# Stores cut at row 112, and the first loads in halves on two queues

### Which function is being tuned?

```python
x = concatenate([input[:, o:o + 369] for o in (0, 3, 6)], axis=-1)   # cut so that 369 steps are left
h = einsum('btd,od->bto', x, W) + b                                  # token layer
h = h + attn(layernorm(h))      # Wi, causal conv of 4 taps, Wg, scan over time, Wo
h = h + ffn(layernorm(h))       # binarized w1, gelu, binarized w2
```

### What does the change do?

Every store of 123 rows becomes two, of rows 0 to 111 and 112 to 122. For the last sequence ScalarE issues the second one of each tile. At the start, x(0) comes as two halves on SyncE's queue, and the first third of the token weights as two halves on ScalarE's queue. VectorE makes the high part of that third (ScalarE did before), ScalarE rounds x(0) in halves, and TensorE takes the products with the low part of x third by third. The parameter operations of VectorE and one ScalarE exponential move behind this. The warm-up has 10 matmuls instead of 11.

```diff
+OUT_ROWS = (slice(0, 112), slice(112, TT))
-WARM_UP = 11
+WARM_UP = 10
...
 @block.sync
             def store(n, p):
                 need(sp_eng, out_ready, n + 1)
-                sp_eng.dma_start(out[n], outb[0:TT, p]).then_inc(out_stored[p], 16)
+                for rows in OUT_ROWS:
+                    sp_eng.dma_start(out[n][rows], outb[rows, p]).then_inc(out_stored[p], 16)
 
             def store_tiles(n, p, tiles):
                 for t in tiles:
                     sp_eng.wait_ge(tile_ready, t + 1)
-                    sp_eng.dma_start(out[n][:, t], outb[0:TT, p, t]).then_inc(out_stored[p], 16)
-
-            load(0, 0)
-            for k in range(NTOK):
+                    rows = OUT_ROWS[0]
+                    sp_eng.dma_start(out[n][rows, t], outb[rows, p, t]).then_inc(out_stored[p], 16)
+
+            sp_eng.dma_start(x_raw[:, 0, 0], xT[0][:, 0]).then_inc(in_xa, 16)
+            sp_eng.dma_start(x_raw[:, 0, 1], xT[0][:, 1]).then_inc(in_x[0], 16)
+            for k in range(1, NTOK):
...
 @block.scalar
+            for k in range(KX):
+                cols = slice(k * DIM, (k + 1) * DIM)
+                act.dma_start(flat_decay[:, cols], wtokT[:, cols]).then_inc(in_tok0[k], 16)
             act.dma_start(par[:, :], params).then_inc(in_par, 16)
-            act.wait_ge(sp_step, 2)
-            act.activation(sp[:, 2], sp[:, 1], ACT.Exp, scale=-1.0).then_inc(sp_exp, 1)
+            act.preload_act_table_set("natural_log_exp_and_others")
...
-            x_part(0, 0)
-            for k in range(NTOK):
+            act.wait_ge(in_xa, 16)
+            act.activation(x_h[:, 0], x_raw[:, 0, 0], ACT.Copy).then_inc(x0_hi, 1)
+            act.wait_ge(in_x[0], 16)
+            act.activation(x_h[:, 1], x_raw[:, 0, 1], ACT.Copy).then_inc(x_hi, 1)
+            for k in range(1, NTOK):
                 js = slice(k * NJ // NTOK, (k + 1) * NJ // NTOK)
                 hi_part(tok_wh[:, js], tok_raw[:, js], in_tok[k])
+            act.wait_ge(sp_step, 2)
+            act.activation(sp[:, 2], sp[:, 1], ACT.Exp, scale=-1.0).then_inc(sp_exp, 1)
...
                 if part == 3:
                     ffn_hi(n, part)
+            rows = OUT_ROWS[1]
+            for t in range(NT):
+                act.wait_ge(tile_ready, t + 1)
+                act.dma_start(out[n][rows, t], outb[rows, n % 2, t]).then_inc(out_stored[n % 2], 16)
...
 @block.vector
-            split_x(0, 0)
-            for k in range(NTOK):
+            w0_h, w0_l = tok_wh[:, 0:KX], tok_wl[:, 0:KX]
+            for k in range(KX):
+                dve.wait_ge(in_tok0[k], 16)
+                dve.tensor_copy(w0_h[:, k], tok_raw[:, k]).then_inc(w0_hi, 1)
+                dve.wait_ge((x0_hi, x_hi)[k], 1)
+                dve.tensor_tensor(x_l[:, k], x_raw[:, 0, k], raw(x_h[:, k]),
+                                  ALU.subtract).then_inc((x0_lo, x_split)[k], 1)
+            dve.wait_ge(w0_hi, KX)
+            dve.tensor_tensor(w0_l, tok_raw[:, 0:KX], raw(w0_h), ALU.subtract).then_inc(w_lo, 1)
+            parameters()
+            for k in range(1, NTOK):
                 js = slice(k * NJ // NTOK, (k + 1) * NJ // NTOK)
-                lo_part(k + 1, tok_wl[:, js], tok_raw[:, js], tok_wh[:, js])
+                lo_part(k, tok_wl[:, js], tok_raw[:, js], tok_wh[:, js])
...
 @block.tensor
-                pe.wait_ge(x_hi, 1)
-                for k in range(NTOK):
-                    pe.wait_ge(w_hi, k + 1)
-                    add_all(k, (0,))
-                pe.wait_ge(x_split, 1)
-                for k in range(NTOK):
-                    add_all(k, (2,))
+                for k in range(KX):
+                    pe.wait_ge((x0_hi, x_hi)[k], 1)
+                    pe.wait_ge(w0_hi, k + 1)
+                    add_all([k], (0,))
+                    pe.wait_ge((x0_lo, x_split)[k], 1)
+                    add_all([k], (2,))
+                for k in range(1, NTOK):
+                    pe.wait_ge(w_hi, k)
+                    for which in (0, 2):
+                        add_all(range(k * NJ // NTOK, (k + 1) * NJ // NTOK), (which,))
                 pe.wait_ge(w_lo, NTOK)
```

More of the change, by code:

```diff
@@ L225, in tower @@
         in_x = [sem("in_x0"), sem("in_x1")]
+        in_xa, x0_hi, x0_lo = sem("in_xa"), sem("x0_hi"), sem("x0_lo")
+        in_tok0, w0_hi = [sem("in_first_a"), sem("in_first_b")], sem("w0_hi")
         in_tok = [sem(f"in_tok{k}") for k in range(NTOK)]
@@ L398, in _ @@
             steps(body)
-            sp_eng.wait_ge(out_stored[0], 16 * (NSEQ // 2))
-            sp_eng.wait_ge(out_stored[1], 16 * (NSEQ // 2 - 1 + NT))
+            sp_eng.wait_ge(out_stored[0], 32 * (NSEQ // 2))
+            sp_eng.wait_ge(out_stored[1], 32 * (NSEQ // 2 - 1 + NT))
         @block.gpsimd
@@ L463, in residual @@
                 if not at(n, 0) and not at(n, 1):
-                    pool.wait_ge(out_stored[p], 8 * (n - p))
+                    pool.wait_ge(out_stored[p], 16 * (n - p))
                 add_residual(n, p)
@@ L498, in body @@
                     pool.wait_ge(xn2_ready, 3 * i + NT)
-                    pool.wait_ge(out_stored[p], 8 * (i - p))
+                    pool.wait_ge(out_stored[p], 16 * (i - p))
                     add_residual(i, p)
@@ L545, in wg_low @@
             def wg_low(k):
-                pool.wait_ge(w_hi, NTOK + 3)
+                pool.wait_ge(w_hi, NTOK + 2)
                 pool.tensor_tensor(wg_l[:, k], stage_c[:, k * 2 * HID:(k + 1) * 2 * HID], raw(wg_h[:, k]),
@@ L551, in wi_low @@
             def wi_low(k, part):
-                pool.wait_ge(w_hi, NTOK + 1 + k)
+                pool.wait_ge(w_hi, NTOK + k)
                 cols = slice(part * HID, (part + 1) * HID)
@@ L879, in sp_op, with parameters @@
                 dve.wait_ge(sp_step, step[0])
-            dve.wait_ge(in_par, 16)
             base = par[:, S_BASE:S_BASE + KH]
-            sp_op(dve.tensor_scalar(sp[:, 0], base, -1.0, None, ALU.mult))
-            sp_op(dve.tensor_tensor(sp[:, 1], base, sp[:, 0], ALU.max))
-            sp_op(dve.tensor_scalar(half_bg[:, :], par[:, S_BG:S_BG + 2 * KH], 0.5, None, ALU.mult))
+            def parameters():
+                dve.wait_ge(in_par, 16)
+                sp_op(dve.tensor_scalar(sp[:, 0], base, -1.0, None, ALU.mult))
+                sp_op(dve.tensor_tensor(sp[:, 1], base, sp[:, 0], ALU.max))
+                sp_op(dve.tensor_scalar(half_bg[:, :], par[:, S_BG:S_BG + 2 * KH], 0.5, None, ALU.mult))
             def series(k):
@@ L1177, in _ @@
             xa_low(1, BANK_T1_SECOND)
-            lo_part(NTOK + 4, flat(wo_l), stage_o, flat(wo_h))
+            lo_part(NTOK + 3, flat(wo_l), stage_o, flat(wo_h))
             softplus_end()
@@ L1336, in _ @@
             dve.wait_ge(outb_ready, n + 1)
-            dve.wait_ge(out_stored[p], 16 * (NSEQ // 2 - 1))
+            dve.wait_ge(out_stored[p], 32 * (NSEQ // 2 - 1))
             for t in range(NT):
@@ L1366, in add, with add_all @@
                                          j == 0 and 0 in which, j == NJ - 1 and 1 in which)
-                def add_all(k, which):
+                def add_all(js, which):
                     for t in range(NT):
-                        for j in range(k * NJ // NTOK, (k + 1) * NJ // NTOK):
+                        for j in js:
                             add(t, j, which)
-                pe.wait_ge(x_hi, 1)
-                for k in range(NTOK):
-                    pe.wait_ge(w_hi, k + 1)
-                    add_all(k, (0,))
-                pe.wait_ge(x_split, 1)
-                for k in range(NTOK):
-                    add_all(k, (2,))
+                for k in range(KX):
[8 more added lines that the diff above has]
+                        add_all(range(k * NJ // NTOK, (k + 1) * NJ // NTOK), (which,))
                 pe.wait_ge(w_lo, NTOK)
```

### Where does the old version spend its time?

How to read it: one execution, slowest core, us unless ns; L and a number is a source line. 1 busy time by engine, 2 the same in 40 slices (tenths; PEclk the granted TensorE clock), 3 DMA queues, 4 the chain that set the end, 5 groups by cost and what they waited for, 6 DMA issues and landing times.

```text
span 586.5 us, 10367 instructions
## 1 busy us (share of the span) xinstructions
PE 567.8 (97%) x3920; PEld 562.4 (96%) x3920; DVE 517.2 (88%) x1134; ACT 441.4 (75%) x664; POOL 199.7 (34%) x203
## 2 busy tenths in 40 slices
PE   8999999999999999999999999999999999999991
PEld 8989889999999999999999999999999999999991
DVE  6889898998989899898989989898998989888971
ACT  5788977959697795959779596876959688696840
POOL 0641236062342605234160523516053351403240
PEclk9999999999999999999999999999999999999997
DMA  8610000001010010101001010100101000000001
GB/s 308 240 34 2 0 2 22 32 2 53 1 46 8 14 40 1 53 1 44 11 6 47 1 53 1 42 13 3 51 2 53 1 20 9 6 22 1 2 27 52
DMA packets 6350, 19.43 MB, mean 33 GB/s; under 512 B 630, under 2 KB 999, under 8 KB 5916
## 3 DMA queue, kind: packets, MB, share of 16 engines
q1 hardware_dynamic: 6156, 18.75, 9.9%
q10 hardware_dynamic: 144, 0.02, 0.0%
HBM read 12.71 MB, written 6.05 MB: 32 GB/s over the span
## 4 chain that ended last, share of the span: by engine, by line
PE 82%; DVE 8%; ACT 5%; issue 2%; DMA 1%; POOL 1%; SPq 0%; DVEq 0%; ACTq 0%; POOLq 0%
PE ps L1352 78%; PE ps L1424 3%; DVE uc L1059 2%; DVE state L1108 1%; DVE state L1116 1%; DMA decay<-wtokT 1%; DVE state L1101 1%; ACT g L739 1%; ACT decay L710 1%; DVE g_l L1131 1%; DVE u_l L1083 0%; DVE u_l L1122 0%; ACT u_h L681 0%; ACT g_h L746 0%; ACT beta L723 0%
## 5 line engine op out<-in xcount | busy, mean ns | idle before, releaser
L443 POOL TENSOR_TENSOR v_l<-v,v_h 128x1230 fp32r<-128x1230 f32 x13 | 44.3, 3404 | 199.6 <-ACT v_h L613 199.6
L1352 PE MATMUL ps<-u_h,wg_h 128*128 128x370 f32 x270 | 91.4, 338 | 0.3 <-DVE u_l L1083 0.3
L1352 PE MATMUL ps<-w_sign,g_h 128*123 128x256 f32 x384 | 89.1, 281 | 0.8 <-DVE g_l L1131 0.8
L1352 PE MATMUL ps<-u_l,wg_h 128*128 128x370 f32 x270 | 89.7, 332 | 0.0
L1352 PE MATMUL ps<-u_h,wg_l 128*128 128x370 f32 x270 | 89.4, 331 | 0.0
L1352 PE MATMUL ps<-w_sign,g_l 128*123 128x256 f32 x384 | 89.2, 281 | 0.0
L1352 PE MATMUL ps<-xb_h,w_sign 128*128 128x370 f32 x256 | 86.2, 337 | 1.1 <-DVE xb_l L1094 1.1
L1352 PE MATMUL ps<-xb_l,w_sign 128*128 128x370 f32 x256 | 84.8, 331 | 0.0
L1059 DVE SCALAR_TENSOR_TENSOR uc<-ps,par,uc 128x368 f32<-128x368 f32 (+2 forms) x144 | 77.5, 592 | 1.6 <-ACT uc L662 0.9
L739 ACT ACTIVATE g<-ps,par,alpha 128x369 f32<-128x369 f32 x128 | 75.9, 699 | 2.7 <-PE ps L1352 2.6
L1352 PEld LDWEIGHTS ps<-w_sign,g_h 128*123 128x123 f32 x384 | 69.1, 184 | 1.1 <-ACT gate L670 1.0
(11 more groups left out here) (188 smaller groups left out, 1607.2 us busy)
## 6 DMA issues: line engine op xcount, KB each, us to landing
x_raw<-xT SPq DMA_DIRECT2D x16, 375.0 KB, 8.9
out<-sums SPq DMA_DIRECT2D x15, 369.0 KB
g<-wgT SPq DMA_DIRECT2D x1, 1152.0 KB, 10.2
sums<-w1T SPq DMA_DIRECT2D x1, 1024.0 KB, 12.6
sums<-w1N SPq DMA_DIRECT2D x1, 1024.0 KB, 7.8
decay<-wtokT SPq DMA_DIRECT2D x3, 256.0 KB, 4.4
uc<-wiT SPq DMA_DIRECT2D x1, 768.0 KB, 7.9
uc<-w2T SPq DMA_DIRECT2D x1, 512.0 KB, 4.1
```

The source lines that it names most:

```text
L443: pool.tensor_tensor(v_l[:, :, :, :].rearrange("p j k t -> p (j k t)"), v[:, :, :, :].rearrange("p j k t -> p (j k t)"), raw(v_h[:, :, :, ...
L1352: ins = pe.matmul(acc, a, b, start=(first and k == 0), stop=(last and k == len(pairs) - 1))
```

### How long did it take before?

| what | value |
|---|---|
| time, median of 3 runs | 589.04 us (588.75 to 589.4) |
| profiled execution, its own time | 588.39 us |
| its span | 586.5 us |
| TensorE busy | 567.8 us (97%) |
| VectorE busy | 517.2 us (88%) |
| ScalarE busy | 441.4 us (75%) |
| GpSimd busy | 199.7 us (34%) |
| DMA, HBM read and written | 12.71 MB and 6.05 MB |
| first slice of 14.7 us: DMA engines' mean busy share, rate | 8 tenths, 308 GB/s |
| load of the parameters, 16 KB, issue to landing | 2.7 us |

### What was expected?

TensorE was taken to bound the middle, untouched by the change, so only the two ends move: 589.0 - 8.0 (final stores) - 0.1 (start) = 580.9 us, range 579.6 to 582.6 us.

### Faster or slower?

Change in run time: -1.6%.

| | before | after |
|---|---|---|
| median | 588.89 us (588.6 to 589.4, 4 runs) | 579.6 us (579.42 to 580.07, 4 runs) |
| profiled execution, its own time | 588.39 us | 579.55 us |
| its span | 586.5 us | 577.7 us |
| VectorE's last sum ends | 574.82 us | 574.66 us |
| from there to the end of the span | 11.68 us | 3.04 us |

The ratio is 0.9843, with a 95% interval of 0.9825 to 0.986. The change is faster by 9.3 us, and the predicted range (579.6 to 582.6 us) holds the measured 579.6 with nothing to spare. Of the 8.8 us by which the span is shorter, 8.64 us lie behind VectorE's last sum and 0.16 us ahead of it. TensorE's granted clock is 1.00 (2.4 GHz) up to 574 us in both traces, so the clock has no part in the difference.

What follows compares the result with a forecast made beforehand.

Steps and rivals of the forecast that it cites:

- The end is set by the last small store: Kernel end: last small store issued near 574.9, span ends about 578.4 us, removing about 8 us.
- a landing like that of the 16 KB parameter load: Kernel end: the last small store lands about 2.7 us after its issue, as that load took.
- 0.8 us: Kernel end: time counted from the last store's landing to the span's end, taken as in the kernel before.
- TensorE wins 0.7 us at the start, VectorE gives it no use, count 0.1 us: Start: six early matmuls save TensorE about 0.7 us, but VectorE is the next limit; 0.1 us counted.
- The store rate is set by something the engines share: Kernel end: tail stays, and fuller VectorE delays the start 1 us, giving 590.0 us; chance of slower 0.02.

### Why the time fell by 9.3 us, and where the forecast was right and wrong

**The main cause is the spread of the final stores over the DMA engines.** With the stores cut at row 112 and the start left as it was, the kernel took 579.73 us, against 579.6 us with both parts of the change and 588.9 us with neither. With the new start alone it took 588.71 us, a ratio of 1.0003 (0.9993 to 1.0012). The runs that moved the cut fit one reading: a store is dealt to as many of the 16 DMA engines as the largest number up to 16 that divides its row count.

The tail is the time from VectorE's last sum to the end of the span. The work of the DMA engines in it is the share of SyncE's queue times the window times 16. The small packets, those under 512 B, are counted over all last stores, the first tile's included:

| rows of the larger store | 123 | 111 | 119 | 112 |
|---|---|---|---|---|
| largest divisor up to 16 | 3 | 3 | 7 | 16 |
| engine work in the tail, us of one engine | 36.0 | 39.4 | 37.7 | 33.7 |
| that work over the divisor, us | 12.0 | 13.1 | 5.4 | 2.1 |
| tail, us | 11.7 | 11.1 | 6.6 | 3.0 |
| rows of the smaller store, and their largest divisor up to 16 | none | 12, 12 | 4, 4 | 11, 11 |
| small packets | 12 | 60 | 44 | 108 |
| median, us | 588.9 | 587.6 | 583.5 | 579.6 |

The windows begin at 574 us, a little ahead of the last sum, and the work includes the smaller stores of SyncE's queue, which lie on other engines too (so 13.1 us for 111 rows is too long by that part). With 119 rows the tail is over 1 us longer than the division gives, and why was not taken apart. The work hardly changes and the tail goes down as the divisor goes up. Moving one single row from the larger store to the smaller (111 and 12 in place of 112 and 11) put 8.0 us back, with the number of transfers and their queues unchanged. So neither the number of transfers nor the second queue made the gain. What it is worth that ScalarE and not SyncE issues the last small stores was not measured by itself.

The small packets count the engines more directly. These are the packet lines of the four traces from the first tile's store (from 572.7 us, with row 111 from 572.4) to the end of the span, in the table's order:

```profile
DMA packets 504, 0.76 MB, mean 55 GB/s; under 512 B 12, under 2 KB 381, under 8 KB 504
DMA packets 552, 0.76 MB, mean 58 GB/s; under 512 B 60, under 2 KB 429, under 8 KB 552
DMA packets 536, 0.76 MB, mean 89 GB/s; under 512 B 44, under 2 KB 413, under 8 KB 536
DMA packets 600, 0.76 MB, mean 151 GB/s; under 512 B 108, under 2 KB 477, under 8 KB 600
```

Without the small ones each has 492 packets, one for each of the 123 rows of what is stored last (the sequence before the last, and three tiles, each cut in two where there is a cut). The small ones are as many as there would be with one for each engine of each store: 12 = 4 x 3, 60 = 4 x 3 + 4 x 12, 44 = 4 x 7 + 4 x 4 and 108 = 4 x 16 + 4 x 11.

The Trainium skill, page "DMA: Bandwidth & Descriptors", section "Why a DMA increments its semaphore by 16 and not by 1", states the rule: a transfer issued from SyncE or ScalarE runs on the largest number of engines, up to 16, that divides the slowest dimension of both its sides (here the row count). By that rule, the four traces agree.

**"The end is set by the last small store": right in the main.** The landing of the last store did end the work. The store that came last was SyncE's of 112 rows and 112 KB, issued at 575.0 us, and not the 11 rows on ScalarE's queue, which moved nothing from 576.45 us on. The forecast was 578.4 us for a sum that ends at 574.8, a tail of 3.6 us made of the issue, a landing like that of the 16 KB parameter load (2.7 us) and 0.8 us. It measured 3.04 us. **The term that was mis-sized is the way from the last issue to the end of the span: 3.5 us were counted and it took 2.7.** SyncE stops issuing at 575.44 us and then waits 1.8 us for the stores, so the last landing is at 577.2, 2.2 us behind its issue and not 2.7, with 0.5 us from there to the end. The 0.8 us had been read from the end of the data (576.9 here), and so held 0.3 us of landing that the 2.7 already had. The issue came 0.2 us later behind the sum than forecast, which leaves 0.6 us of the miss of 1.3 us.

The load's 2.7 us was a stand-in, and that it fitted this well is in part luck. The data of the first tile's store, of the same size and issued at 572.80 us with nothing ahead of it, was over by 574.3 us, 1.5 us behind its issue; that of the last was over 1.9 us behind its own. So by estimate 0.4 us of it went by in a queue that the prediction did not have.

**The rest of the miss** is mostly in the base. The forecast took the difference of spans off the median of 589.04 us, but the profiled execution of before, from which the 11.7 us of tail were read, was one of its faster ones (588.39 us). The medians differ by 9.3 us and the spans by 8.8. The measured time lies at the very end of the predicted range for these two reasons.

**"TensorE wins 0.7 us at the start, VectorE gives it no use, count 0.1 us": right in outcome.** TensorE came to the second sequence's token layer 0.73 us earlier, and VectorE's first add of a token tile 0.12 us earlier. The add starts when the last weight mix ends (the mixes are four VectorE operations on the token weights ahead of it). With that mix moved behind the layer norm's moments, the way from the first mix to the first add shrank from 3.26 to 2.65 us. But the whole time did not fall: 579.71 us.

**What the forecast left out at the start** is that the landing of the loads varies more than the edit can give. With the new start, ScalarE began to round the last third of the token weights at 6.27, 6.69, 6.86, 7.38 and 7.65 us in five executions (the fourth, at 7.38, with the mix moved), and VectorE's last sum ended at 574.42, 574.64, 574.66, 574.99 and 575.84 us, in the same order. The edit also put the parameter load behind the halves of the token weights, and VectorE's parameter operations ahead of its low parts of the weights. In the two late executions VectorE stood still for that load, up to 1.33 us and until 7.49 us; with the old start it was there by 3.46 us. With the old start the two recorded last sums are at 574.82 and 574.84 us. So the 0.16 us between the traces of before and after is no measured gain of the start.

**"The store rate is set by something the engines share": did not happen.** While data moves, the rate in the tail rose from some 63 to some 260 GB/s.

### What carries over to other kernels?

Before the last stores of a kernel are reordered, look at the DMA busy share in the stretch behind the last computation: a flat 1 or 2 tenths means that few engines carry all of it, and the row count's largest divisor up to 16 says how many, as in the four cuts here. Cut a row count such as 123 into a multiple of 16 and a small rest; one row off that multiple gave back 8 of 9 us. In the middle of this kernel, where TensorE is busy 97% of the span, the same slow stores cost nothing that shows: with the stores alone changed, VectorE's last sum ended at 574.84 us, against 574.82 before.

### What did the runs show of the hardware that was not expected?

- SyncE's last two issues took 1.04 us with the cut at row 112, 2.41 us at row 119 and 2.51 us at row 111. Engines that are still busy with earlier stores do not explain this alone: in the kernel before, whose three engines had data until 585.7 us, the same two took 0.43 and 0.46 us. The cause stays open.
- Issued at the same time, the last third of the token weights was there for ScalarE up to 1.4 us apart in different executions (6.27 to 7.65 us).
- GpSimd's 123x3 power operation took 1.18 us beside a VectorE operation with two SBUF inputs, and 0.87 us in each of the six other traces, with VectorE idle. The Trainium skill, page "GPSIMD Engine Reference", section "Key points", says that the two contend for SBUF in that case; by that, the trace agrees, though only one trace has the slow case.
